# Scatters two groups behind in one GpSimd loop over pairs of groups, from four output tiles

## The edit

GpSimd's loops by expert become one loop over pairs of groups, in which the gathers of group g+4 (counted from the scattered group g) stand before the scatters of group g. The first scatter of each group now waits until both scatters of the group before have landed. ScalarE writes to four output tiles instead of two, so a tile is written again when the scatter of two groups before has landed. The total number of groups is made even, and the least counts per expert become 5, 3 and (last expert) 4. The steps that count the groups stand behind the one-hot tiles of the last batch, group 3 is written out too, and the last group has a stage of its own.

```diff
-            def scatter(g, a, ix=scatter_ix, y=y_out):
+            def scatter(g, a, odd_group):
+                slot = 2 * odd_group + a
+                for landed in range(2) if a == 0 else ():
+                    pool.wait_ge(scattered[landed], 16 * (g + 1))
                 pool.wait_ge(scatter_ix_done, 2 * g + a + 1)
                 wait_before(pool, (early_listed, 1), y_scaled, 2 * g + a + 3)
...
@@ gpsimd
             for a in range(2):
                 gather(3, a)
             for a in range(2):
+                scatter(1, a, 1)
+            for a in range(2):
                 gather(4, a)
-            for a in range(2):
-                scatter(1, a)
-            def stage(g, e, place):
-                for a in range(2):
-                    gather(g + 2, a)
-                if place == 1:
-                    scattered_before(g - 1)
-                for a in range(2):
-                    scatter(g - 1, a)
-            g = later_groups(pool, stage)
...
+            for a in range(2):
+                gather(5, a)
+            pool.wait_ge(starts_step, 1)
+            last_pair = pool.value_load(pairs[0:1, 0:1], min_val=0, max_val=LIST // 4 * E - 2) + 1
+            with pool.Fori(2, last_pair) as i:
+                for odd_group in range(2):
+                    for a in range(2):
+                        gather(2 * i + 2 + odd_group, a)
+                    for a in range(2):
+                        scatter(2 * i - 2 + odd_group, a, odd_group)
+            for back in (2, 0):
+                for odd_group in range(2):
+                    for a in range(2):
+                        scatter(2 * last_pair - back + odd_group, a, odd_group)
@@ scalar
             def scale(g, a):
+                slot = g % 2 * 2 + a
                 act.wait_ge(y_biased, 2 * g + a + 3)
-                act.wait_ge(scattered[a], 16 * (g + 1))
-                act.activation(scatter_ix[a][:], lists[:, bass.ds(2 * g + a, 1)], ACT.Copy).then_inc(scatter_ix_done, 1)
-                act.activation(y_out[a][:], y_raw[a][:], ACT.Identity, scale=gate_now[:, a:a + 1])\
+                wait(act, scattered[a], 16 * g)
+                act.activation(scatter_ix[:, bass.ds(slot, 1)], lists[:, bass.ds(2 * g + a, 1)], ACT.Copy).then_inc(scatter_ix_done, 1)
+                act.activation(y_out[:, bass.ds(slot * D, D)], y_raw[a][:], ACT.Identity, scale=gate_now[:, a:a + 1])\
...
             power(B - 1)
+            act.activation(gelu_ready[:], b1_sb[:, 0:1], ACT.Gelu)
...
             for a in range(2):
+                hidden_high(2, a)
+            for a in range(2):
                 gathered_high(3, a)
-            for a in range(2):
-                hidden_high(2, a)
...
+            def last_stage(g, e):
+                for a in range(2):
+                    scale(g - 1, a)
+                for f in range(FC):
+                    gelu(g, f, e)
+                for a in range(2):
+                    hidden_high(g, a)
@@ vector
+            col_one_hot(last, others)
+            for a in range(2):
+                add_bias(1, a, 0)
+            for t in range(TB):
+                row_one_hot(last, t, others)
+            for a in range(2):
+                keep(3, a)
+            for a in range(2):
+                hidden_low(2, a)
             vec.wait_ge(chosen_summed, B + 1)
             step = stepper(tiles_step, 0)
...
-            step(vec.tensor_scalar(tiles_i[:], tiles_i[:], 3.0, None, ALU.max))
-            step(vec.tensor_scalar(tiles_i[:, 0:1], tiles_i[:, 0:1], float(EARLY + 1), -2.0, ALU.max, ALU.add))
...
-            col_one_hot(last, others)
-            for t in range(2):
-                row_one_hot(last, t, others)
-            for a in range(2):
-                add_bias(1, a, 0)
-            for t in range(2, TB):
-                row_one_hot(last, t, others)
-            for a in range(2):
-                keep_gates(3, a)
-            for a in range(2):
-                gathered_low(3, a)
-            for a in range(2):
-                hidden_low(2, a)
+            step(vec.tensor_tensor(tiles_i[:], tiles_i[:], fewest[:], ALU.max))
...
+            step(vec.tensor_tensor(tiles_i[:], tiles_i[:], one_more[:], ALU.add))
+            sums_to(starts_f[:], tiles_i[:])
+            step(vec.tensor_scalar(starts[:, 1:E + 1], starts_f[:], -2.0, None, ALU.add))
+            vec.tensor_scalar(pairs[:], starts_f[:, E - 1:E], 0.5, -2.0, ALU.mult, ALU.add).then_inc(starts_step, 1)
             vec.wait_ge(listed, B)
             vec.tensor_tensor(list_sums[:, others, :], list_sums[:, others, :], ps_list[:, others, :], ALU.add)\
                 .then_inc(list_summed, 1)
             vec.wait_ge(list_summed, B + 2)
             vec.tensor_scalar(lists_apart[:], list_sums[:], float(T // 2), None, ALU.add).then_inc(lists_made, 1)
+            for a in range(2):
+                gathered_low(3, a)
+            for a in range(2):
+                add_bias(2, a, 0)
             vec.wait_ge(lists_placed, 16)
             for a in range(2):
-                next_index(3, a)
+                keep(4, a)
+            for a in range(2):
+                gathered_low(4, a)
+            for a in range(2):
+                hidden_low(3, a)
@@ tensor
             make_lists(B - 1, range(1, E))
+            for a in range(2):
+                down(2, a, 0)
+            up(3, 0)
+            for a in range(2):
+                turn_rows(4, a)
...
+            def last_stage(g, e):
+                for a in range(2):
+                    down(g - 1, a, e)
+                up(g, e)
```

More of the change, by code:

```diff
@@ L103, in adaln_moe @@
         gate_now = sb(ctx, "gate_now", [P, 2], F32)
-        scatter_ix = [sb(ctx, f"scatter_ix{a}", [P, 1], I32) for a in range(2)]
+        scatter_ix = sb(ctx, "scatter_ix", [P, 4], I32)
+        odd = sb(ctx, "odd", [P, E], I32)
+        odd_to = sb(ctx, "odd_to", [P, E], F32)
+        odd_i = sb(ctx, "odd_i", [P, 1], I32)
+        odd_f = sb(ctx, "odd_f", [P, 1], F32)
+        one_more = sb(ctx, "one_more", [P, E], F32)
+        pairs = sb(ctx, "pairs", [P, 1], I32)
+        gelu_ready = sb(ctx, "gelu_ready", [P, 1], F32)
         early_from = sb(ctx, "early_from", [P, 1], F32)
@@ L110, in adaln_moe @@
         starts_f = sb(ctx, "starts_f", [P, E], F32)
+        fewest = sb(ctx, "fewest", [P, E], I32)
         tiles_to = sb(ctx, "tiles_to", [P, E, E], F32)
@@ L172, in adaln_moe @@
         y_raw = [sb(two, f"y_raw{a}", [P, D], F32) for a in range(2)]
-        y_out = [sb(two, f"y_out{a}", [P, D], F32) for a in range(2)]
+        y_out = sb(two, "y_out", [P, 4 * D], F32)
         b2_sb = sb(two, "b2_sb", [P, E, D], F32)
-        sb(two, "to_routing", [P, 160], F32)
-        y_last = [sb(two, f"y_last{a}", [P, D], F32) for a in range(2)]
-        last_scatter_ix = [sb(two, f"last_scatter_ix{a}", [P, 1], I32) for a in range(2)]
         ps_hid = ps(two, "ps_hid", [P, FC, D])
@@ L265, in adaln_moe @@
         ROUTE, GATE, SLOT = 6, 4, 5
-        SETUP_STEPS = 18
+        SETUP_STEPS = 21
         block = ctx.enter_context(nc.Block())
@@ L289, in halves, with later_groups @@
             return wide.rearrange("p (h c) -> p h c", h=2)
-        def later_groups(eng, stage):
+        def later_groups(eng, stage, last_stage):
             eng.wait_ge(starts_step, 1)
@@ L300, in later_groups @@
                     stage(first + 1, e, 1)
-                with eng.Fori(first + 2 if e else EARLY, last) as g:
+                with eng.Fori(first + 2 if e else EARLY + 1, last - 1 if e == E - 1 else last) as g:
                     stage(g, e, 2)
                 first = last
-            return first
+            last_stage(last - 1, E - 1)
+            return last
         def expert_before(e, place):
@@ L418, in gather @@
                     .then_inc(gathered[a], 16)
-            def scatter(g, a, ix=scatter_ix, y=y_out):
+            def scatter(g, a, odd_group):
+                slot = 2 * odd_group + a
+                for landed in range(2) if a == 0 else ():
+                    pool.wait_ge(scattered[landed], 16 * (g + 1))
                 pool.wait_ge(scatter_ix_done, 2 * g + a + 1)
                 wait_before(pool, (early_listed, 1), y_scaled, 2 * g + a + 3)
-                pool.indirect_dma_start(out, bass.IndirectOffsetOnAxis(ap=ix[a][:, 0:1], axis=0),
-                                        y[a][:], None, compute_op=ALU.add).then_inc(scattered[a], 16)
-            def scattered_before(g):
-                for a in range(2):
-                    pool.wait_ge(scattered[a], 16 * (g + 1))
+                pool.indirect_dma_start(out, bass.IndirectOffsetOnAxis(ap=scatter_ix[:, slot:slot + 1], axis=0),
+                                        y_out[:, slot * D:(slot + 1) * D], None, compute_op=ALU.add)\
+                    .then_inc(scattered[a], 16)
             def batch(b, before, last):
@@ L462, in _ @@
             for a in range(2):
-                scatter(0, a)
+                scatter(0, a, 0)
```

(92 more changed lines are left out.)

## The program it belongs to

```python
h = base(x) + 2.0 * lora(x, cond)                  # 4096 x 512
logits = cosine(h, centroids) + h @ w_route.T      # 4096 x 8
gates = softmax over the two largest logits        # the other six are 0
y_e = gelu(h @ w1[e] + b1[e]) @ w2[e] + b2[e]      # e = 0..7
out = x + sum over e of gates[:, e] * y_e
```

## Baseline

| what | value |
|---|---|
| time, median of 3 runs | 473.73 us (472.59 to 474.79) |
| the profiled execution: its own time, its span | 474.85 us, 473.0 us |
| busy in the span: TensorE, VectorE, ScalarE, GpSimd | 418.7, 303.0, 247.5, 221.9 us |
| TensorE busy from 250 to 450 us, in four stretches of 50 | 47.22, 44.90, 47.78, 45.94 us |
| scatters issued from 250 to 450 us (two a group) | 54 |
| granted TensorE clock from 180 to 200, 200 to 220, 250 to 300 us | 0.93, 0.73, 1.00 |
| gather to landing, scatter to landing, median, from 250 to 450 us | 4.2, 5.0 us |

### One profiled run, no edit

How to read it: one execution, slowest core, us unless ns; L and a number is a source line. 1 busy time by engine, 2 the same in 40 slices (tenths; PEclk the granted TensorE clock), 3 DMA queues, 4 the chain that set the end, 5 groups by cost and what they waited for, 6 DMA issues and landing times.

```text
span 473.0 us, 10705 instructions
## 1 busy us (share of the span) xinstructions
PE 418.7 (89%) x3096; PEld 384.2 (81%) x3096; DVE 303.0 (64%) x802; ACT 247.5 (52%) x593; POOL 221.9 (47%) x181
## 2 busy tenths in 40 slices
PE   3999999999999997769798989989989989889960
PEld 2999999999999996658697877878868878779840
DVE  2445879889788987915475664756746756655640
ACT  2445655455565367514556656556556656546450
POOL 0011211101201544155567767677667776676672
PEclk9999999999999999869899999999989999989995
DMA  7467676686776754368878878877778687797784
GB/s 247 174 213 219 199 246 218 209 245 228 231 205 202 247 144 97 73 141 184 168 138 145 156 129 157 154 126 156 117 148 146 136 166 120 152 143 136 134 154 64
DMA packets 37699, 78.85 MB, mean 167 GB/s; under 512 B 10256, under 2 KB 10640, under 8 KB 37024
## 3 DMA queue, kind: packets, MB, share of 16 engines
q0 software_dynamic: 16512, 39.64, 46.0%
q1 hardware_dynamic: 21152, 38.79, 26.3%
HBM read 50.90 MB, written 35.78 MB: 183 GB/s over the span
## 4 chain that ended last, share of the span: by engine, by line
PE 42%; DMA 28%; issue 10%; DVE 10%; ACT 3%; POOL 2%; SPq 1%; POOLq 1%; ACTq 0%; DVEq 0%
PE ps_xc L1134 20%; DMA rows<-xc_rows,gather_ix 15%; DMA out<-y_out,scatter_ix 10%; PE ps_rows L1242 3%; PE ps_y L1126 2%; PE ps_y L1127 2%; PE ps_y L1128 2%; ACT y_out L615 2%; DVE row_hot L807 2%; PE ps_lora L1126 2%; DMA bias_col<-in_base_bT 2%; PE ps_lora L1127 1%; PE ps_lora L1128 1%; POOL out L424 1%; DVE y_raw L1009 1%
## 5 line engine op out<-in xcount | busy, mean ns | idle before, releaser
L424 POOL DMA_INDIRECT out<-y_out,scatter_ix x70 | 114.4, 1635 | 59.2 <-ACT y_out L615 26.5
L416 POOL DMA_INDIRECT rows<-xc_rows,gather_ix x76 | 77.7, 1023 | 44.3 <-issue 20.8
L1126 PE MATMUL ps_hid<-g_hi,w_hi 128*128 128x256 f32 x288 | 81.7, 284 | 0.6 <-DVE g_lo L994 0.6
L1127 PE MATMUL ps_hid<-g_lo,w_hi 128*128 128x256 f32 x288 | 81.5, 283 | 0.0
L1128 PE MATMUL ps_hid<-g_hi,w_lo 128*128 128x256 f32 x288 | 81.5, 283 | 0.0
L1242 PE MATMUL ps_rows<-ident,rows 128*128 128x128 f32 x296 | 45.4, 287 | 23.8 <-DMA rows<-xc_rows,gather_ix 22.8
L1126 PE MATMUL ps_y<-w_hi,h_hi 128*128 128x512 f32 x144 | 62.6, 435 | 2.8 <-DVE h_lo L1001 2.1
L1009 DVE TENSOR_TENSOR y_raw<-ps_y,b_sb 128x512 f32<-128x512 f32 x72 | 49.6, 690 | 16.3 <-PE ps_y L1128 16.1
L1242 PEld LDWEIGHTS ps_rows<-ident,rows 128*128 128x128 f32 x296 | 32.2, 143 | 33.9 <-issue 25.5
L1127 PE MATMUL ps_y<-w_lo,h_hi 128*128 128x512 f32 x144 | 59.6, 414 | 0.0
L1128 PE MATMUL ps_y<-w_hi,h_lo 128*128 128x512 f32 x144 | 59.3, 412 | 0.0
(11 more groups left out here) (149 smaller groups left out, 826.5 us busy)
## 6 DMA issues: line engine op xcount, KB each, us to landing
x_in<-in_xT SPq DMA_DIRECT2D x32, 256.0 KB, 4.3
w_raw<-in_weights SPq DMA_DIRECT2D x16, 512.0 KB, 4.6
xc_rows<-xc SPq DMA_DIRECT2D x32, 256.0 KB, 2.3
out<-in_x SPq DMA_DIRECT2D x30, 256.0 KB, 3.9
b_sb<-in_b SPq DMA_DIRECT2D x8, 256.0 KB, 4.7
rows<-xc_rows,gather_ix POOLq DMA_INDIRECT x76, 4.3
out<-y_out,scatter_ix POOLq DMA_INDIRECT x70, 5.0
base_nat<-in_base_w SPq DMA_DIRECT2D x1, 1024.0 KB, 5.1
```

Source lines behind the costliest of these rows:

```text
L416: pool.indirect_dma_start(rows[a][:], None, xc_rows[0:EARLY_BATCHES * TB * P, :] if early else xc_rows, bass.IndirectOffsetOnAxis(ap=gathe ...
L424: pool.indirect_dma_start(out, bass.IndirectOffsetOnAxis(ap=ix[a][:, 0:1], axis=0), y[a][:], None, compute_op=ALU.add).then_inc(scattered[ ...
L1126: pe.matmul(dst, sta[0], mov[0], start=start, stop=False)
L1127: pe.matmul(dst, sta[0], mov[1], start=False, stop=False)
```

## On the chip

New time over old: 1.065, so slower.

| | before | after |
|---|---|---|
| time, median of 4 runs | 474.26 us | 505.01 us (504.21 to 506.27) |
| ratio, with its 95% interval | 1 | 1.065 (1.061 to 1.070) |
| span of the profiled execution | 473.0 us | 504.5 us |
| groups, from first to last | 36 | 36 |
| first scatter of group 2, of group 35 | 216.23, 460.63 us | 216.70, 492.50 us |

The change made the kernel 6.5% slower. The 33 steps account for all of it: 33 times (8.36 - 7.41) is 31.4 us, and the spans differ by 31.5 us. The beginning and the end barely moved, and no group was added. The two lines of GpSimd's timeline behind the step of the changed kernel; those of the kernel before stand in the earlier trace rows.

What follows compares the result with a forecast made beforehand. The prediction took TensorE, 6.9 us a group, as nearest bound before, and scatters at about 7.3 us as the pace after; 473.7 - 3.6 (steady part) - 2 (start) = about 468.5 us, range 458 to 477 us.

Steps and rivals of the forecast that it cites:

- the chain: On GpSimd, every group's first scatter waits until both scatters of the group before have landed; up to 7.45 us a group.
- 7.3 us a group: Pace expected of the scatters in the steady part, longer than TensorE's 6.9 us; 7.41 us before.
- a gain of 3.6 us: Time the steady part, 33 steps from group 2 to group 35, was to save.
- three terms: Between groups' scatters on GpSimd: second scatter's start 1.95 us after the first, its landing 5.2 us later, then some 0.3 us.
- the distance of the two scatters: On GpSimd, a group's second scatter starts 1.95 us after its first.
- some 0.3 us to go on: On GpSimd, time from the second scatter's landing to the next group's first scatter.
- The landing: Second scatter's start until its landing was seen: 5.2 us, or 5.0 us at the median.
- the nearest bound: In the second part, TensorE: busy 185.8 us over 27 groups from 250 to 450 us, 6.9 us a group.
- an earlier start of the scatters: At the steady part's start, group 2's scatter comes about 2 us earlier, since group 4's gather no longer waits 12.83 us.
- the gathers go out two groups earlier: On GpSimd, gathers are issued two groups earlier, removing TensorE's waits for gathered rows, 15.5 us in all.
- The way to a slower kernel: Register work between landing and next scatter makes the chain 7.6 us a group, kernel 478 us; slower had chance 0.21.
- The other side: Landings get quicker and TensorE sets the pace instead of the scatters; kernel near 458 us.

## Afterwards

### Why the prediction was wrong

It forecast 468.5 us (458 to 477), a gain of about 1%; the kernel takes 505.01 us.

**The main cause.** Every group's first scatter waits until both scatters of the group before have landed. That makes a serial chain over all groups: a scatter, 1.9 us later the second, 5.4 us until that has landed, 1.0 us until the next first scatter starts. A step, from one group's first scatter to the next one's, took 8.36 us, against 7.41 us before, and over the 33 steps from group 2 to group 35 that is 31.4 us. Set into the kernel before as its only edit, this wait gave 504.81 us, the time of the changed kernel. With the rest of the change kept and each half waiting only for itself (the second halves added into a second tensor, so that the output lacks them), the kernel took 449.69 us; with that second tensor and the full wait, 505.08 us.

**The chain was right, its length was not.** The prediction named the chain and the way it could make the kernel slower, and then gave it 7.3 us a group, so that it counted a gain of 3.6 us where 31.4 us were lost. Of its three terms, the distance of the two scatters held: 1.95 us forecast, 1.94 us on average. The term that failed is the last, "some 0.3 us to go on": it was 0.97 to 1.04 us in each of the 33 steps. The 0.30 us was taken from two scatters back to back, where the second had not been held. After a wait, the sequencer steps through the waits that are left; in one turn at the end of the kernel, 0.49 us between two of these steps are time for which the profile shows nothing. Over 33 steps, 0.73 us makes 24 us. The landing was set too short as well: 7.3 us goes with about the median of 5.0 us of the kernel before, and the mean of the changed kernel was 5.39 us, another 13 us. (The 5.2 us that the prediction also names run to the start of ScalarE's next instruction; that scatter had landed after 5.07 us.)

**It could have been read before.** The kernel before already had this very wait where the expert changes, at seven of its 33 steps. Those seven took 8.01 to 9.44 us, 8.56 us on average, and the other 26 took 7.09 us. At six of the seven the scatter started 1.03 or 1.04 us after the landing that it waited for. One of them, in GpSimd's timeline of the kernel before:

```profile
301.04 1.58 POOL L424 DMA_INDIRECT out<-y_out,scatter_ix  x1 [0.30 <-issue]
...
307.40 1.62 POOL L424 DMA_INDIRECT out<-y_out,scatter_ix  x1 [2.18 <-ACT y_out L615]
```

The scatter at 301.04 us landed after 5.33 us, and the next one started 1.03 us later, at 307.40 us. The line names ScalarE's scaling, which ended just before; the time from the landing is that of the changed kernel. With 1.0 us in the place of 0.3 us, the prediction's own sum is about 8 us a group, longer than 7.41 us, and its forecast would have been a slower kernel.

**A rest in some steps.** Five of the 33 steps take 9.2 to 9.7 us, some 7 us together above 8.05 us. In each of the five the second scatter landed only 6.3 to 6.6 us after its start. Why some landings are slower was not tried.

**What set the pace before.** The prediction took TensorE, 6.9 us a group, for the nearest bound. In part of the time it was not. From the chain of waits of the kernel before, 318 to 332 us:

```profile
323.19 5.03 DMA out<-y_out,scatter_ix
328.22 0.02 issue
...
328.39 0.09 ACT scatter_ix L614
...
328.50 0.72 ACT y_out L615
329.21 0.02 issue
329.24 0.02 POOLq L32
329.26 0.52 issue
...
329.82 0.66 issue
330.48 5.07 DMA out<-y_out,scatter_ix
```

A half's scatter landed after 5.03 us, ScalarE refilled the tile, which ended 1.0 us later, and the half's next scatter started 1.3 us after that. From 323.19 to 330.48 us that is 7.3 us. So here the pace was that of a scatter chain, through ScalarE and with one half only. Of the 26 steps without the wait for both halves, 15 took 6.55 to 6.96 us, about TensorE's own length; the mean of 7.41 us is a mix of these, the slower ones and the seven with the wait. The change took ScalarE out of that turn (1.0 us) and put the other half in (1.9 us): 7.3 - 1.0 + 1.9 is 8.2 us, near the 8.36 us measured. With each half waiting only for itself the chain is an estimated 5.2 + 1.0 = 6.2 us, and there a step took 6.66 us with TensorE busy for 97.5 of 100 us. That is 6.5 us of busy time a group, against 6.9 us in the kernel before and 7.1 us in the changed one (127.3 of 150 us at 8.36 us a step), so the 6.9 us were no floor either.

**The start.** The prediction gave 2 us for an earlier start of the scatters. TensorE's work did come sooner: group 4's first bias addition moved from 230.49 to 222.58 us. But group 2's scatter came 0.5 us later, since it now stands behind group 6's gathers, which went out at 214.12 and 215.45 us. With the wait in place the 8 us were lost again, as the scatters set the pace from there on. The prediction also had the gathers go out two groups earlier; by the order of GpSimd's loop it is one, since they stood three groups ahead of the scatters before and stand four ahead now.

**The two sides of the range.** The way to a slower kernel was named: a longer chain, by work between the landing and the next scatter. It was priced at 7.6 us a group and 478 us, and "slower" had a chance of 0.21. The other side, 458 us with TensorE setting the pace, does not come out of its own terms: 33 steps of 6.9 us and the 2 us of the start give about 455 us.

**Why the order is needed at all.** The Trainium skill (DMA: Bandwidth & Descriptors, Rules for kernel authors) says that an accumulating transfer reads its destination and writes it later, so that another write to the same bytes in between is lost, and that one has to wait for the earlier transfer's semaphore. No run here shows a lost addition. By the way the lists are built, a token stands once in a list, so two scatters of one expert should not meet in a row (argued from the code, not tried). The kernel before waited for both halves only where the expert changes, and the single loop over pairs, which does not know the expert, waits everywhere.

### What to carry to other kernels

Before an order between transfers is made stricter, write out the ring that it closes, one turn with every term, and compare it with the time per step that the trace shows: a wait that costs little once per expert can set the pace when it stands in every step. If the same wait already stands somewhere in the kernel, its steps there have the price: here seven steps of 8.56 us beside 26 of 7.09 us. Read the price of going on after a wait from a place where the engine was held, not from instructions back to back, and take a landing at its mean, since the slow ones add up in a chain. And where the named releaser cannot be the input by the count of its semaphores, look for what else the engine waited for.

### What the runs showed of the hardware

In the changed kernel a scatter with an add of 128 rows of 2 KB, issued from GpSimd, landed 5.2 us (median of the second halves; 4.8 to 6.5 from 250 to 450 us) after its instruction started, and about as late (5.2 to 5.4 us) at the end, where almost nothing else moved. So other transfers are not what makes it long. With each half waiting only for itself, the DMA engines were busy for 0.87 to 0.89 of the time from 250 to 350 us, against 0.71 in the changed kernel.

After a landing that GpSimd had stood waiting for, its next scatter started 0.97 to 1.04 us later (33 steps of the changed kernel); between scatters and gathers that were not held, 0.30 us pass.

The Trainium skill (DMA: Bandwidth & Descriptors, Anatomy of one DMA — SWDGE (gpsimd) path) gives a fit of about 2.0 us and the bytes over 436 GB/s for a transfer issued on this path. An estimate by it for 256 KB is 2.6 us; the trace has 5.2 us for this one, indirect and with an add, so it does not agree here, and the measurement decides.
